# Loading the pieces of x in pairs: transfers of 2 MB with rows of 16 KB beside transfers of 1 MB with rows of 8 KB

### Which function is being tuned?

```python
def layer(x, w_dq, w_dkv, w_uq, w_ukv, w_o, w_up, w_down):     # x: (2, 4096, 2048) float32
    cq = t5_layer_norm(x @ w_dq)                  # (.., 128)
    q = cq @ w_uq                                 # 16 heads of 96 + 32, the 32 with rope
    ckv_kr = x @ w_dkv                            # (.., 128 + 64)
    kv = t5_layer_norm(ckv_kr[..., :128]) @ w_ukv # 4 heads: k 64, v 256; k_rope = rope(ckv_kr[..., 128:])
    attn = softmax(causal(q @ k.T / sqrt(128))) @ v
    x = layernorm(x + attn @ w_o)
    h = square(relu(bitlinear(x, w_up)))          # 8-bit activations, ternary weights
    return layernorm(x + bitlinear(h, w_down))
```

### Which lines change?

For n below 28, pieces n and n+1 with n mod 5 equal to 0 or 3 are loaded by one transfer of 2 MB into two neighbouring slots (0 and 1, or 3 and 4), with 16 KB in a row; the piece between (n mod 5 = 2) and the last four pieces are loaded alone, as before. The host lays the two pieces of a pair side by side. Both pieces of a pair count as landed on one semaphore, and the transfer is issued when both slots are free. The constants, which were issued behind piece 0, are now issued behind the pair 0 and 1, and w_uq behind the pair 3 and 4. The order of pieces, the slots, and the work of every other engine stay.

```diff
-SLOT, LAND, PRIOR = {}, {}, {}
+SLOT, LAND, LANDED_BY, PRIOR = {}, {}, {}, {}
+PAIRED = 28
+
+
+def second_of_pair(item):
+    return item[0] == "x" and item[1] < PAIRED and item[1] % 5 in (1, 4)
+
+
 _uses, _user = [0] * 6, [None] * 6
 for _p, _it in enumerate(STREAM):
     _s = _p % 5 if _p < N5 else (0, 1, 2, 5)[(_p - N5) % 4]
     SLOT[_it], PRIOR[_it] = _s, _user[_s]
-    _uses[_s] += 1
     _user[_s] = _it
-    LAND[_it] = 16 * _uses[_s]
+    if second_of_pair(_it):
+        LANDED_BY[_it], LAND[_it] = _s - 1, LAND["x", _it[1] - 1]
+    else:
+        _uses[_s] += 1
+        LANDED_BY[_it], LAND[_it] = _s, 16 * _uses[_s]
...
-    x_pc = din("x_pc", (32, P, D))
+    x_pc = din("x_pc", (32 * P * D,))
...
-        ring = [at(f"ring{i}", D, F32, R_R + 8192 * i) for i in range(3)]
-        ring += [at(f"ring{i + 3}", D, F32, R_Y + 8192 * i) for i in range(2)]
-        ring += [at("ring5", D, F32, R_I)]
+        ring_pair = {0: at("ring01", 2 * D, F32, R_R), 3: at("ring34", 2 * D, F32, R_Y)}
+        ring2, ring5 = at("ring2", D, F32, R_R + 16384), at("ring5", D, F32, R_I)
+        ring = [ring_pair[0][:, 0:D], ring_pair[0][:, D:2 * D], ring2, ring_pair[3][:, 0:D], ring_pair[3][:, D:2 * D], ring5]
...
         def landed(e, item):
-            e.wait_ge(ring_landed[SLOT[item]], LAND[item])
+            e.wait_ge(ring_landed[LANDED_BY[item]], LAND[item])
...
+                def x_piece(n):
+                    if second_of_pair(("x", n)):
+                        return
+                    two = second_of_pair(("x", n + 1))
+                    for item in (("x", n), ("x", n + 1))[0:1 + two]:
+                        if PRIOR[item]:
+                            consumed(s, PRIOR[item])
+                    slot, cols = SLOT["x", n], D * (1 + two)
+                    s.dma_start(out=(ring_pair if two else ring)[slot][:],
+                                in_=x_pc[n * P * D:n * P * D + P * cols].rearrange("(p c) -> p c", c=cols)
+                                ).then_inc(ring_landed[slot], 16)
...
                 for item in STREAM[:N5]:
-                    piece(item)
+                    if item[0] == "x":
+                        x_piece(item[1])
+                    else:
+                        piece(item)
                     if item == ("x", 0):
                         s.dma_start(out=constf[:], in_=consts_f).then_inc(consts, 16)
                         s.dma_start(out=constb[:], in_=consts_b).then_inc(consts, 16)
...
-    x_pc = np.ascontiguousarray(
-        xs[pos].reshape(NCH, 512, 4, 4, P).transpose(0, 2, 4, 3, 1).reshape(32, P, D))
+    x_pc = xs[pos].reshape(NCH, 512, 4, 4, P).transpose(0, 2, 4, 3, 1).reshape(32, P, D)
+    x_runs, n = [], 0
+    while n < 32:
+        w = 2 if second_of_pair(("x", n + 1)) else 1
+        x_runs.append(x_pc[n:n + w].transpose(1, 0, 2).reshape(-1))
+        n += w
+    x_pc = np.ascontiguousarray(np.concatenate(x_runs))
```

More of the change, by code:

```diff
@@ L221, in _write @@
         Q4 = [at(f"q4_{i}", D, BF16, R_Q + 4096 * i) for i in range(OWN)]
-        ring = [at(f"ring{i}", D, F32, R_R + 8192 * i) for i in range(3)]
-        ring += [at(f"ring{i + 3}", D, F32, R_Y + 8192 * i) for i in range(2)]
-        ring += [at("ring5", D, F32, R_I)]
-        ringi = [r.bitcast(I32) for r in ring]
+        ring_pair = {0: at("ring01", 2 * D, F32, R_R), 3: at("ring34", 2 * D, F32, R_Y)}
+        ring2, ring5 = at("ring2", D, F32, R_R + 16384), at("ring5", D, F32, R_I)
+        ring = [ring_pair[0][:, 0:D], ring_pair[0][:, D:2 * D], ring2, ring_pair[3][:, 0:D], ring_pair[3][:, D:2 * D], ring5]
+        pair0i = ring_pair[0].bitcast(I32)
+        ringi = [pair0i[:, 0:D], pair0i[:, D:2 * D], ring2.bitcast(I32), None, None, ring5.bitcast(I32)]
         Kf = at("kf", NCH * D, BF16, R_K)
@@ L416, in _ @@
             def _(s):
-                sources = {"x": x_pc, "wo": wo_pc, "ws": w_pc, "wf": w_pc}
+                sources = {"wo": wo_pc, "ws": w_pc, "wf": w_pc}
                 def piece(item):
```

### What does the profiler show before the change?

How to read it: one execution, slowest core, us unless ns; L and a number is a source line. 1 busy time by engine, 2 the same in 40 slices (tenths; PEclk the granted TensorE clock), 3 DMA queues, 4 the chain that set the end, 5 groups by cost and what they waited for, 6 DMA issues and landing times.

```text
span 1014.6 us, 16430 instructions; the slowest of 8 cores (1009.2 to 1014.6 us)
## 1 busy us (share of the span) xinstructions
PE 943.1 (93%) x5296; PEld 475.7 (47%) x5376; DVE 603.8 (60%) x820; ACT 495.4 (49%) x561; POOL 282.0 (28%) x169
## 2 busy tenths in 40 slices
PE   1688888999999999999999999999999999999996
PEld 1566744444444444444444444444444444444444
DVE  4255654466766655238888855555568997633444
ACT  0277876899899999944351233334313650000001
POOL 3777553112212212000010222222233124322200
PEclk9899999999999999999999999999999999999998
DMA  9999925179999985558887558877738744644044
GB/s 285 340 339 329 339 96 166 34 217 308 324 296 336 335 266 180 155 177 279 277 275 278 188 186 290 273 263 264 261 142 256 241 166 128 204 166 167 1 167 166
DMA packets 32480, 232.36 MB, mean 229 GB/s; under 512 B 3600, under 2 KB 3728, under 8 KB 4496
## 3 DMA queue, kind: packets, MB, share of 16 engines
q1 hardware_dynamic: 30672, 220.82, 65.4%
q10 hardware_dynamic: 1584, 9.44, 2.6%
q0 software_dynamic: 144, 1.05, 0.3%
HBM read 218.71 MB, written 12.58 MB: 228 GB/s over the span
## 4 chain that ended last, share of the span: by engine, by line
PE 77%; DMA 8%; ACT 4%; DVE 4%; issue 4%; POOL 1%; SPq 0%; DVEq 0%; ACTq 0%; POOLq 0%
PE ps L925 19%; PE ps L1012 16%; PE ps L773 10%; PE ps L749 10%; PE ps L871 6%; PE ps L982 5%; DMA ring<-w_pc 5%; DMA ring<-x_pc 3%; PE ps L787 3%; PE ps L595 2%; ACT e L1620 2%; ACT kf L1553 1%; PE ps L671 1%; PE ps L1031 1%; PE ps L812 1%
## 5 line engine op out<-in xcount | busy, mean ns | idle before, releaser
L1620 ACT ACTIVATE e<-ps,negB 128x1536 bf16<-128x1536 f32 (+3 forms) x197 | 268.9, 1403 | 27.2 <-PE ps L752 13.8
L560 POOL TENSOR_SCALAR wq<-ring 128x2048 bf16<-128x2048 int32 x64 | 126.1, 1981 | 412.3 <-DVE ring L1318 201.9
L925 PE MATMUL ps<-xqA,wq 128*128 128x512 bf16 x1024 | 222.0, 379 | 1.1 <-ACT xqA L1654 1.1
L1012 PE MATMUL ps<-wq,hT 128*128 128x512 bf16 x721 | 158.2, 379 | 0.8
L925 PEld LDWEIGHTS ps<-xqA,wq 128*128 128x128 bf16 x1024 | 100.1, 98 | 121.2 <-issue 1.5
L749 PE MATMUL ps<-q,kf 128*128 128x512 bf16 (+3 forms) x568 | 150.0, 362 | 5.5 <-ACT e L1620 3.9
L773 PE MATMUL ps<-e,zt 128*128 128x512 bf16 (+3 forms) x554 | 142.8, 363 | 7.1 <-DVE obe L1239 2.1
L1012 PEld LDWEIGHTS ps<-wq,hT 128*128 128x128 bf16 x736 | 72.0, 98 | 86.8
L549 POOL CAST wob<-ring 128x2048 bf16<-128x2048 f32 x32 | 59.7, 1893 | 188.9 <-PE ps L787 183.7
L871 PE MATMUL ps<-wp,q 128*128 128x512 bf16 x500 | 111.2, 379 | 0.6
L1685 ACT ACTIVATE rl<-ps 128x512 f32<-128x512 f32 x64 | 38.2, 597 | 149.0 <-PE ps L925 132.9
(11 more groups left out here) (173 smaller groups left out, 1016.5 us busy)
## 6 DMA issues: line engine op xcount, KB each, us to landing
ring<-w_pc SPq DMA_DIRECT2D x128, 1024.0 KB, 8.5
ring<-x_pc SPq DMA_DIRECT2D x32, 1024.0 KB, 13.8
ring<-wo_pc SPq DMA_DIRECT2D x32, 1024.0 KB, 9.4
out_own<-y SPq DMA_DIRECT2D x7, 1024.0 KB, 3.9
y<-x_own SPq DMA_DIRECT2D x5, 1024.0 KB, 11.0
y<-x_dram ACTq DMA_DIRECT2D x4, 1024.0 KB, 9.9
x_dram<-yt ACTq DMA_DIRECT2D x3, 1024.0 KB, 12.0
yt<-x_own SPq DMA_DIRECT2D x2, 1024.0 KB, 24.0
```

Source lines behind the costliest of these rows:

```text
L560: p.tensor_scalar(wq[n % 8][:], ringi[SLOT[("wf", n)]][:], 1.0, -1.0, op0=ALU.min, op1=ALU.max).then_inc(pool4_, 1)
L925: i = e.matmul(bank(bnk), wq[n % 8][:, k % 4 * 512 + b * P:k % 4 * 512 + (b + 1) * P], ap3(xqA, half * 4 * D + k * P, [[OWN * D, P], [D, 4 ...
L1012: i = e.matmul(bank(DOWN_BANK[oc][q]), hT[:, kb * 1024 + q * P:kb * 1024 + (q + 1) * P], wq[n % 8][:, k % 4 * 512:(k % 4 + 1) * 512], star ...
L1620: a.activation(E[k % 3][:, 0:p_.width], ps[:, at0:at0 + p_.width], AF.Exp, scale=CSC, bias=negB[:, p_.n:p_.n + 1]).then_inc(act2, 1)
```

### What were the times without the change?

| | |
|---|---|
| time, median of 3 runs | 1016.1 us (1015.78 to 1016.44) |
| profiled execution, its own time | 1016.32 us |
| span of its slowest core, core 0 | 1014.6 us |
| spans of the 8 cores | 1009.2 to 1014.6 us |
| PE busy over the span | 943.1 us (93%) |
| POOL, ACT, DVE busy | 28%, 49%, 60% |
| DMA, mean over the span | 229 GB/s |
| loads of x | 32 of 1024 KB, median 13.8 us from issue to landing |

### What was expected?

Load queue, GpSimd's casts and TensorE were taken to run neck and neck, TensorE waiting for pieces up to about 60 us. 1016.1 + 2.1 + 0.3 = 1018.5, less about 0.6 for long rows: 1017.9 us, range 1014.5 to 1020.3.

### What happened to the run time?

New time over old: 1.0036, so close to no change.

The kernel with the pairs takes 1019.8 us (median of 6 runs, 1018.4 to 1021.1) against 1015.9 us for the kernel before in the same comparison (median of 6): ratio 1.0036, 95% interval 1.0025 to 1.0047. It is slower by about 3.6 us by the ratio (3.8 by the two medians). The profiled execution took 1019.72 us, with spans of 1012.2 to 1018.0 us; the spans' mean over the eight cores is 1014.9 us, before 1011.7 us.

The account below looks back on a forecast made before the run.

Parts of the forecast that it names:

- the pair lands as one: Loads of x: a pair's first piece becomes usable one piece later; its second lands as before but waits behind the first's cast.
- nothing behind the phase takes the loss back: Behind the phase that loads x: nothing there takes the lateness back; no separate size given.
- the pairs behind piece 16 hide in the delay that is already there: Pairs after 15 and 16: they fall within the slack that the new delay itself gives; nothing added to the sum.
- where the loss begins: TensorE up to about 60 us: it waited for cast pieces until piece 12; the sum has no term for pairs before piece 10.
- Pieces 10 to 12 and the pair 15 and 16: GpSimd's casts: piece 12 done at 63.9 instead of 61.84 us, 2.1 us on TensorE's path; pair 15 and 16 may add 0.3.
- A little: TensorE ahead of 50 us: longer idle gaps may hold its clock low somewhat longer; no number given.
- The credit that was not paid: Load queue: rows of 16 KB save only 1 to 2% on 13 pieces, about 0.6 us.
- The rival in which long rows load 8% faster: Loads: 0.25 us saved a piece, piece 12 lands over 3 us earlier, about 1014 us; chance of faster 0.15.
- More slack for later pieces: TensorE from piece 12 on: 12.9 us for four pieces against 12.5 us of loading, so every later piece has more slack.

### Why the prediction had the direction and half of the size

**Main cause.** A transfer of 2 MB tells of its landing once, at its end, so the first piece of a pair can be cast only when the second has landed too. On core 0, piece 5 was cast at 40.64 us instead of 36.78, piece 10 at 56.72 instead of 53.12. TensorE was fed from hand to mouth up to piece 8 and had 1.1 us or less in reserve for pieces 10 to 12 (core 0), so this lateness went into its path: 2.9 us by the keys of the first group at 48 us, 3.2 us by 70 us, 3.4 us at piece 31, the last piece of x, and 3.2 us in the mean span of the cores. What shows it is the kernel before with the one edit that GpSimd waits for the second piece before it casts the first: transfers, rows and slots as before, 336 GB/s as before, and a ratio of 1.0034 (1.0021 to 1.0046), against 1.0036 for the whole change.

**Forecast and outcome.** Forecast were 1017.9 us, 1.8 over before, with slower and no change almost equally likely; measured were 1019.8, a ratio of 1.0036, 3.6 us. The forecast was right in its mechanism (the pair lands as one, the second piece queues behind the cast of the first), in that nothing behind the phase takes the loss back, and in that the pairs behind piece 16 hide in the delay that is already there: from 70 to 127 us only 0.2 us were added. It was wrong in where the loss begins, as the next paragraph tells, and had half of its size. That the measured time still lies inside the stated range owes something to the width of the range (1014.5 to 1020.3).

**The step that failed: where the loss begins.** The sum put the pairs ahead of piece 10 at nothing. It held that TensorE waited for its pieces up to about 60 us, since its first matmul on piece 12 started at 61.99 us and the cast of that piece ended at 61.84; no other reason is given. By that reading an earlier lateness would be gone again by piece 12. Two things in it were wrong. TensorE's idle time ahead of 48 us was itself the wait for those pieces: piece 5 came behind the 1 MB of w_uq, TensorE had waited 4.6 us for it before, and with the pair it had to wait until 42.68 us instead of 38.82. Idle time that ends with a landing is no reserve against a later landing of the same piece. And TensorE no longer waited for piece 12: on core 0 of the kernel before its last waits were 0.27 us for piece 11 and then 0.86 us for ScalarE, so hardly anything was left to take a lateness back. Only piece 7, a single transfer for which TensorE had waited 1.33 us on that core, took back 1.0 us in the mean of the cores (3.2 us late at piece 6, 2.2 at piece 7), and the pair 8 and 9 made it 2.9 again. With pairs up to piece 9 alone the kernel took 1.0036 (1.0023 to 1.0048) of before, and TensorE was 3.0 us late at 48 us and 2.9 at piece 31.

**The term that was too small.** Pieces 10 to 12 and the pair 15 and 16 were put at 2.1 + 0.3 = 2.4 us. With pairs from piece 10 on alone, TensorE is 2.4 us late at piece 12, 2.7 at 70 us and 3.2 at piece 31, ratio 1.0035 (1.0022 to 1.0049). The pair 15 and 16 added nothing (2.8 us late before and behind it); the pair 13 and 14 added 0.3 and the pair 25 and 26 0.4. A fall of the granted clock on three of the cores is a part of this. Neither half adds to the other: both halves together, 3.6 us, cost what each costs alone. So a loss of this kind goes by the largest lateness less what lay ready there, taken once, and the clock comes on top.

**The clock.** "A little" was said of it. Between 30 and 50 us the mean granted clock of the eight cores fell from 0.86 to 0.81, at most 20 x 0.05 = 1.0 us of full-speed work. On the one core that had kept 1.00 throughout before, it fell to 0.50 from 43 to 46 us, and that core lost most at piece 31: 127.9 against 123.0 us. What the clock costs in the mean of the cores is not shown for the full change: with the same pairs in rows of 8 KB it was lower still, 0.74 from 30 to 50 us, and TensorE was no later for it (2.4 us at the keys, 3.1 at piece 31). How large this term can be showed with one pair alone, pieces 13 and 14: TensorE waited 3.67 us for it on one core, and then ran 6 us at 0.50. In the mean of the cores it was 2.6 us late at piece 13 and 4.9 at piece 14; the kernel took 1.0042 (1.0028 to 1.0056) of before, with ten of the eleven pairs gone. The Trainium skill, "TensorE: Matmul & The Clock Gate", Part 1, says that the array's clock has two levels, 1.2 and 2.4 GHz, and is set by how busy the engine has lately been; the trace agrees, with 0.50 behind the wait and 1.00 ahead of it.

**The credit that was not paid.** 0.6 us were taken off for faster loading in rows of 16 KB. The mean rate from 50 to 100 us went from 335.4 down to 327.6 GB/s; with the same pairs in rows of 8 KB it was 330.3, and the ratio 1.0031 (1.0019 to 1.0043), which overlaps that of the long rows. The last piece of x was cast no earlier, at 119.5 us as before. The rival in which long rows load 8% faster has nothing to show for it. The Trainium skill, "DMA: Bandwidth & Descriptors", section Bandwidth, puts a core's share at about 358 GB/s when both cores of an HBM domain stream; the 335 GB/s of the kernel before lie 6% below that, so by this page there was little to win, an estimate, and no kernel here came above 339.1 GB/s in the mean of its cores over that stretch.

**More slack for later pieces.** This was inferred from a cadence of 12.9 us against 12.5 us of loading. Piece 20 did lie ready 1.35 us and piece 23 2.6 us, but piece 25 only 0.4 us. With the last three pairs alone the kernel took 1.0025 (1.0015 to 1.0036) of before, where ever-growing slack would give nothing. In the full change these pairs are nearly hidden, because the delay was there already.

### What carries over to other kernels?

A transfer is also the grain in which its data can be used: joining two pieces makes the first late by the loading of one, and where the reader takes pieces as they land, that lateness is paid once, however many pairs there are: here either half of the pairs, and even one pair in the middle, cost as much as all eleven. A queue that was busy without a gap with 1 MB transfers gained nothing from 2 MB ones here. Judge the reserve of a reader by how long a piece lay ready before it was taken, piece by piece, and add the clock wherever the new wait of TensorE gets long.

### What was not expected of the hardware?

One late pair in a stretch that used to run at full clock made TensorE later (4.9 us at piece 31) than eleven pairs (3.4 us), in one trace of each; the intervals of the times, 1.0042 (1.0028 to 1.0056) and 1.0036 (1.0025 to 1.0047), overlap. The traces show how: the early pairs delay TensorE before piece 13 and leave it to wait 0.43 us there instead of 3.67 (core 0 of the full change, core 3 with the one pair), and its clock stays at 1.00 there.

From 50 to 100 us the queue is busy but moves a little less where pairs are in flight all along: 327.6, 330.3 and 329.6 GB/s with pairs in long rows, pairs in short rows, and late pairs, against 335.4 to 339.1 in the kernel before, with GpSimd's wait alone, and with early pairs alone. It does not come with every pair: from 20 to 50 us, with the early pairs in flight, the full change moves 341 GB/s and the kernel before 337. Whether the later issue of the pairs or something else is the reason was not tried; it cost no time that the comparisons show.
